# Expert row loads and result stores issued from SyncE's queue instead of GpSimd's

**Trace summary.** How to read it: one execution, slowest core, us unless ns; L and a number is a source line. 1 busy time by engine, 2 the same in 40 slices (tenths; PEclk the granted TensorE clock), 3 DMA queues, 4 the chain that set the end, 5 groups by cost and what they waited for, 6 DMA issues and landing times.

```text
span 1706.5 us, 24104 instructions
## 1 busy us (share of the span) xinstructions
PE 1259.5 (74%) x7112; PEld 675.8 (40%) x7198; DVE 1249.0 (73%) x4139; ACT 921.6 (54%) x2172; POOL 412.5 (24%) x578
## 2 busy tenths in 40 slices
PE   6988979887332334256678899977899879988877
PEld 2444544444111112031145656512465435655622
DVE  5988979988789999868655566677667756554563
ACT  2998988886354444412344566544344445544555
POOL 0111102002000000004555345365310162321151
PEclk7989989999755556557799999988899999998999
DMA  3020100100393000012312566433111234545420
GB/s 113 25 70 5 51 25 29 52 0 1 108 321 93 5 6 11 1 44 88 113 61 85 168 186 190 143 89 60 52 35 28 73 76 125 156 108 152 131 66 25
DMA packets 141387, 135.41 MB, mean 79 GB/s; under 512 B 75218, under 2 KB 114455, under 8 KB 141203
## 3 DMA queue, kind: packets, MB, share of 16 engines
q1 hardware_dynamic: 126185, 101.99, 20.5%
q0 software_dynamic: 13440, 31.48, 6.1%
q10 hardware_dynamic: 1632, 0.39, 0.1%
HBM read 95.96 MB, written 47.27 MB: 84 GB/s over the span
## 4 chain that ended last, share of the span: by engine, by line
PE 41%; DVE 36%; issue 7%; ACT 6%; DMA 3%; SPq 3%; another core or an unknown queue 2%; POOL 1%; DVEq 0%; ACTq 0%; POOLq 0%
PE PS L575 36%; DVE RA L1731 6%; DVE nmx L1486 6%; DVE RA L1735 4%; PE PS L571 4%; DVE RA L1289 4%; DVE RA L1292 3%; DMA RA<-wd 1%; SPq L2275 1%; DVE RB L1289 1%; DMA RA<-scr 1%; PE PS L942 1%; DVE RB L1292 1%; DVE RA L1454 1%
## 5 line engine op out<-in xcount | busy, mean ns | idle before, releaser
L575 PE MATMUL PS<-RA 125*128 125x512 bf16 (+6 forms) x2283 | 540.1, 347 | 112.5 <-DVE nmx L1486 66.4
L1486 DVE TENSOR_REDUCE nmx<-PS 128x1 f32<-128x512 f32 x512 | 347.1, 686 | 241.3 <-PE PS L575 215.2
L1927 ACT ACTIVATE RA<-PS 128x512 f32<-128x512 f32 x512 | 295.6, 598 | 250.3 <-PE PS L575 176.2
L575 PEld LDWEIGHTS PS<-RA 125*128 125x128 bf16 (+4 forms) x2368 | 231.7, 132 | 380.7 <-DVE nmx L1486 150.6
L575 PE MATMUL PS<-RA,Vs 128*32 128x512 f32 x1240 | 202.9, 650 | 3.4 <-ACT RA L1927 1.0
L2053 ACT ACTIVATE RA<-RA 128x8 f32<-128x8 f32 x511 | 107.5, 210 | 142.9 <-DVE RA L1731 142.7
L571 PE MATMUL PS<-ident,RB 128*128 128x128 f32 (+2 forms) x331 | 62.1, 332 | 158.5 <-DVE RB L1664 142.9
L1289 DVE TENSOR_SCALAR RA<-PS 128x1024 f32<-128x1024 f32 x96 | 117.0, 1219 | 22.1 <-PE PS L575 21.9
L1877 ACT ACTIVATE RA<-RA,nm 128x512 f32<-128x512 f32 x192 | 128.8, 725 | 1.1 <-POOL nm L2223 0.9
L1292 DVE CUSTOM_DVE_ANT_0 RA<-RA,RB 128x512 f32<-128x512 f32 x192 | 125.1, 689 | 3.3
L571 PE MATMUL PS<-ident,RA 128*128 128x128 f32 x768 | 108.2, 286 | 25.8 <-ACT RA L1883 17.4
(11 more groups left out here) (310 smaller groups left out, 2044.5 us busy)
## 6 DMA issues: line engine op xcount, KB each, us to landing
RA<-scr SPq DMA_DIRECT2D x288, 96.0 KB
RA<-wd SPq DMA_DIRECT2D x48, 384.0 KB
RA<-wd SPq DMA_DIRECT2D x96, 160.0 KB
xd<-Otok SPq DMA_DIRECT2D x36, 256.0 KB, 3.3
RA<-xd POOLq DMA_DIRECT2D x72, 128.0 KB, 3.7
scr<-parts SPq DMA_DIRECT2D x48, 128.0 KB
yd<-RB POOLq DMA_DIRECT2D x48, 128.0 KB, 3.2
wd<-in_L_ffn_W SPq DMA_DIRECT2D x2, 2048.0 KB, 14.8
```

What stands on the lines that cost most here:

```text
L575: return e.matmul(o, l, r, start=first, stop=last)
L1486: e.tensor_reduce(nmx[:, (g + lx) % 3, c:c + 1], bank[(6, 0)[i % 2]], AX.X, ALU.max, negate=True).then_inc(*ROWMAX.up(layer, n, i))
L1927: e.activation(chunk(layer, k, i), bank[(1, 5)[i % 2]], ACT.Exp).then_inc(*EXP.up(layer, k, i))
```

**Starting point.**

| what | value |
|---|---|
| median of 3 runs (lowest to highest) | 1709.62 us (1708.34 to 1714.84) |
| the profiled execution: its own time, its span | 1708.34 us, 1706.5 us |
| busy over the span | PE 74%, DVE 73%, ACT 54%, POOL 24% |
| chain that ended last | PE 41%, DVE 36%, issue 7%, ACT 6%, DMA 3%, SPq 3%, POOL 1% |
| 920 to 1040 us (experts, third layer) | PE 108.19 of 120 us, granted clock 0.96, DMA share 0.54 |
| 1040 to 1200 us (experts, then gathers) | PE 131.55 of 160 us, granted clock 0.93, DMA share 0.44 |
| 1450 to 1625 us (experts, fourth layer) | PE 153.81 of 175 us, granted clock 0.96, DMA share 0.48 |
| SyncE's queue, 1515 to 1570 us, waiting for PE | 2.7 us, 3 times |
| SyncE's queue, 940 to 1000 us, waiting for PE | 27.1 us, 13 times |
| SyncE's queue, 1000 to 1040 us, waiting for PE | 13.4 us, 6 times |
| row loads (page, DMA issues) | RA<-xd POOLq x72, 128.0 KB, 3.7 us to landing |

**Computes.**

```python
x = x + _L2_attn_ref(xn, ...) + _L2_ffn_ref(xn, ...)
...
x = x + _L3_attn_ref(xn, ...) + _L3_ffn_ref(xn, ...)

# _L2_ffn_ref: E = 32 experts, top 4, inner width 96
topk_w, topk_idx = jax.lax.top_k(probs, TOP_K)
combine = jnp.sum(jax.nn.one_hot(topk_idx, E, dtype=x.dtype) * topk_w[..., None], axis=1)
g = jnp.einsum('th,ehi->tei', x, w_gate)
u = jnp.einsum('th,ehi->tei', x, w_up)
act = jax.nn.silu(g) * u
eo = jnp.einsum('tei,eih->teh', act, w_down)
routed = jnp.einsum('te,teh->th', combine, eo)

# _L3_ffn_ref: E = 16 experts, top 2, inner width 256
for e in range(E):
    h = jax.nn.silu(xf @ W1[e] + b1[e]) * (xf @ W11[e] + b11[e])
    y = y + (h @ W2[e] + b2[e]) * gates[:, e, None]
```

**Change tried.** The row load (`rows`) and the store of an item's result (`down`) leave GpSimd's list of tasks and are put into SyncE's, with the same operands, waits and semaphores. On SyncE the store stands behind the weight load of a later item that the same task already issues. Number, size and layout of the transfers stay.

```diff
@@ pool_program
         def expert_step(lx, task):
             name, k = task[0], topk[lx]
-            nsh, G = len(shared[lx]), groups[lx]
-            if name == "rows":
-                r = task[1]
-                u = r // 2 % 4
-                pool.wait_ge(SCAT, lx, "all")
-                pool.wait_ge(XTURN, lx, nsh + (r - 7) // G)
-                e.dma_start(XG[:, u, :, :], xd[lx][128 * r:128 * r + 256, :].rearrange("(t p) d -> p t d", p=128)).then_inc(*XGIN[u].up(lx, r // 2))
-                XGIN[u].mark(lx, "all")
-            elif name == "down" and task[1] >= nsh:
-                i = task[1]
-                r = G * (i - nsh)
-                pool.wait_ge(YO_A, lx, i)
-                e.dma_start(yd[lx][128 * r:128 * r + 128 * G, :].rearrange("(t p) d -> p t d", p=128),
-                            YOs[lx][:, i % 6, :].rearrange("p (t d) -> p t d", d=128)).then_inc(*YOUT[i % 6].up(lx, i))
-                YOUT[i % 6].mark(lx, "all")
-            elif name == "gather":
+            if name == "gather":
@@ sp_program
         def expert_step(lx, task):
             name = task[0]
-            nsh = len(shared[lx])
-            if name == "down" and task[1] >= nsh:
+            nsh, G = len(shared[lx]), groups[lx]
+            if name == "rows":
+                r = task[1]
+                u = r // 2 % 4
+                sp.wait_ge(SCAT, lx, "all")
+                sp.wait_ge(XTURN, lx, nsh + (r - 7) // G)
+                e.dma_start(XG[:, u, :, :], xd[lx][128 * r:128 * r + 256, :].rearrange("(t p) d -> p t d", p=128)).then_inc(*XGIN[u].up(lx, r // 2))
+                XGIN[u].mark(lx, "all")
+            elif name == "down" and task[1] >= nsh:
                 i = task[1]
+                r = G * (i - nsh)
                 if i + ahead[lx] < items[lx]:
                     item_weights(lx, i + ahead[lx])
+                sp.wait_ge(YO_A, lx, i)
+                e.dma_start(yd[lx][128 * r:128 * r + 128 * G, :].rearrange("(t p) d -> p t d", p=128),
+                            YOs[lx][:, i % 6, :].rearrange("p (t d) -> p t d", d=128)).then_inc(*YOUT[i % 6].up(lx, i))
+                YOUT[i % 6].mark(lx, "all")
```

**Predicted.** The prediction took TensorE as the limit where the change acts, and added 10 us (fourth layer's late weights) and 8 us (third layer's experts) to 1709.6 us, giving 1728 us, with a range of 1705 to 1754 us.

**Outcome.** New time over old: 1.0053, so slower.

| | before | after |
|---|---|---|
| median us (lowest to highest), 20 runs each | 1708.41 (1700.19 to 1718.02) | 1719.47 (1710.33 to 1725.68) |
| ratio, 95% interval | | 1.0053 (1.0038 to 1.0067) |
| profiled execution: time, span | 1708.34, 1706.5 | 1711.19, 1709.2 |

The kernel is slower by 0.53%, about 9 us (0.0053 x 1708.41). The two profiled executions differ by less, 2.7 us of span: the single executions of one kernel scatter by 15 us and more, so the profiles show where queues fill and who waits, and the timed comparisons carry the sizes.

The account below looks back on a forecast made before the run.

Parts of the forecast that it names:

- GpSimd is off the path, relieving it gives nothing back: Where the change acts, GpSimd's row loads and stores, about 108 us, lie mostly between idle stretches; removing them returns next to nothing.
- SyncE gets 160 issues at 0.7 us: SyncE's queue takes the moved issues at the 0.7 us of its own loads of about this size, adding some 110 us.
- 10 us in the fourth layer, from 19 issues between 1515 and 1570 us less 2.7 us of slack: In that full stretch, 13 stores and about 6 row loads delay weights by about 10 us, which TensorE pays.
- 8 us in the third layer, where the addition nearly fills the queue: In its experts, 92 issues (64 us) meet 80 us of waiting; bursts behind six stack loads use up the lead: 8 us.
- The wait for ScalarE's copy is mostly hidden behind the weight issues: On SyncE, the moved store's wait for ScalarE's copy is mostly covered by weight issues in front; no size given.
- The way to the other side: Rings of five and six items absorb delays, stores issue more cheaply, GpSimd hands on sooner: 1704 us; no separate chance given.

**Why the direction was right and the size twice too large.**

**The main cause.** SyncE's queue of issues got 160 more, 0.43 to 0.46 us each, about 70 us of its time, and what the queue issues for TensorE, which limits these phases, comes later. The kernel became slower by 0.53% (interval 0.38 to 0.67%). Adding 160 idle small transfers to SyncE in the kernel before, with nothing moved, cost as much, 0.49% (0.25 to 0.72%), and cutting each moved transfer in two, with the same bytes, brought the cost to 2.15% (1.80 to 2.49%). That issues on this queue cost time is so shown. Moving only the fourth layer's 68 transfers cost 0.36% (0.23 to 0.49%), moving only the third layer's 92 cost 0.04% (-0.11 to 0.19%); so most of the cost comes with the fourth layer's.

The way from the queue to the end of the kernel is shown only in part. In the profiles the fourth layer's experts, from the first to the last of ScalarE's copies of their results, took 195.2 us before and 197.7 us after, and 197.7 us too with only this layer's transfers moved, at a granted clock of 0.97 each time. The stretch behind the last copy grew from 85.9 to 89.5 us, and why isn't known. The idle transfers reached the same total by other stretches: 5.9 us more in the third layer's experts (166.5 to 172.4 us), 3.4 us in the fourth's and none behind them. That they cost as much in all as the change is therefore partly chance.

The prediction's points in turn:

- *GpSimd is off the path, relieving it gives nothing back.* Held. Its busy time fell from 412.5 to 307.0 us, and nothing came back that outweighs the cost.
- *SyncE gets 160 issues at 0.7 us.* The count held, the price did not. It was taken from stack loads of SyncE's, 96 KB in 24 rows; the row loads (128 KB in 256 rows) and the stores took 0.46 and 0.43 us (medians), so 70 us were added and not 110.
- *10 us in the fourth layer, from 19 issues between 1515 and 1570 us less 2.7 us of slack.* The layer was right, the term too large by the price: with 0.43 us the same sum gives 19 x 0.43 - 2.7 = 5.5 us. The fourth layer's transfers alone cost 6.1 us (0.0036 x 1709; interval 3.9 to 8.4 us). That the two agree so well is in part luck: TensorE's waits for weights and rows in that stretch grew by only 1.2 us in the changed kernel (9.0 to 10.2 us) and by 3.8 us with this layer's transfers alone, and much of the added time appeared behind the experts.
- *8 us in the third layer, where the addition nearly fills the queue.* This is the step that failed. The queue did lose nearly all its idle time there (62.3 us of 140 before, 14.7 after), and TensorE's waits for rows of the changed kernel between 930 and 1120 us came to only 2.7 us, for weights to none (0.6 before). The third layer's transfers alone cost 0.7 us (0.0004 x 1709; interval -1.9 to 3.2 us). A queue that still waited 10% of the time kept up; that six items of weights and four pairs of rows in flight absorbed the bursts behind the stack loads fits this, but no run changed the number of items in flight. A nearly full queue was priced like an overfull one. The price of an issue had its part in this too: at 0.43 us the 92 issues add 40 us to the 80 us of idle time, not 64 us. Only with twice the issues, when the queue waited 3.9 us of 140, did rows cost TensorE 17.7 us between 930 and 1130 us.
- *The wait for ScalarE's copy is mostly hidden behind the weight issues.* Held where weight loads stand in front of the store: 1.4 us of such waits from 920 to 1060 us, 0.2 us from 1515 to 1570 us. The last items of each layer have none in front, and there SyncE waited 5.3 us (1060 to 1120 us) and 11.3 us (1570 to 1634 us). That this was not the main cost is shown by the idle transfers, which cost 0.49% with no such wait added, and by the kernel with the fourth layer's last six stores back on GpSimd: SyncE's waits for the copy fell from 18.3 to 6.6 us, and 0.51% of cost remained (0.33 to 0.69%). Issuing each store one item later took only 3.3 us of the 18.3 away, and its 0.39% (0.21 to 0.58%) leaves room for a small share of the wait.
- *The way to the other side: the rings absorb every delay, issues are cheaper, and GpSimd, freed from its waits, hands on its work sooner.* Issues were cheaper throughout, and in the third layer next to no delay came through, which is why the whole came out at half of the sum. In the fourth layer, where split stores of 1.4 us each fill the queue from 1515 to 1570 us before the change touches it, a cost came through. The gathers came no sooner: from the start of the last copy to that of the first gather it took 3.8 us before and 4.6 us after in the third layer, 3.2 and 5.7 us in the fourth.

Two things looked like causes and weren't borne out. Between the last copy of the fourth layer and the first gather the profile showed 2.5 us more after the change; putting its last six stores back on GpSimd took 2 us of this away and the time stayed 0.51% over before, though a gain of those 2 us could hide in the interval. And TensorE's new waits for row loads suggested that they were the delicate transfer; moved alone they cost 0.04% (-0.18 to 0.27%).

What stays open: TensorE's waits for transfers grew by 4.7 us in the profile of the changed kernel (19.6 against 14.9 us), and the timed cost is 9 us. These waits are no measure of the cost: with only the third layer's transfers moved they were 19.5 us as well, and the kernel was no slower by more than 0.19%. One profile per kernel, with executions that scatter by 15 us, can't say where the rest shows, nor what lengthens the stretch behind the last copy. The two layers' costs add up to 0.40% against 0.53% together, which their intervals allow; whether they add or grow together wasn't settled.

The Trainium skill, DMA: Bandwidth & Descriptors, section Issuing engines are not separate DMA queues, says that transfers started by ScalarE, SyncE or GpSimd end on the same 16 DMA engines, and that starting them from several engines saves only the sequencer's time, "which is usually small relative to the DMA itself". The first half fits this case: 3.2% of the DMA engines' time left the one queue and 3.6% came to the other. The second half holds for one transfer here (0.43 us of 3.1 us to landing); over 160 transfers it came to about 70 us of SyncE's queue, and the kernel was 9 us slower. The same page's section Issuing engine by pattern gives simple loads and stores to SyncE, and calls its path generally faster; the median landing was sooner here (3.7 to 3.2 us and 3.4 to 3.1 us), the worst was later, and the kernel was slower.

**What to carry to other kernels.**

A queue that issues transfers is a resource with a busy share of its own, though the profile does not list it among the busy engines: add up its issues by their durations in the stage in question, and set them against what it waits for others there. Price an issue by the nearest transfer in shape, not by the first at hand (0.35, 0.43, 0.7 and 1.4 us all stood in this queue). In the moved kernels here, added issues cost next to nothing where the queue still waited for others between its bursts (14.7 us of 140), and cost 0.36% of the time in the layer where it had been full for a part of the experts. The idle issues are a warning against taking this for a rule: they went with a longer stretch even where the queue still waited 24.6 us of 140.

**What the runs showed of the hardware.**

The moved transfers carry the same bytes in more packets on SyncE's queue. The DMA lines of the page, before and then after:

```profile
q1 hardware_dynamic: 126185, 101.99, 20.5%
q0 software_dynamic: 13440, 31.48, 6.1%
```

```profile
q1 hardware_dynamic: 163561, 119.83, 24.1%
q0 software_dynamic: 6528, 13.64, 2.9%
```

The 17.84 MB left GpSimd's queue with 6,912 packets, 43 a transfer, and appeared on SyncE's with 37,376, 234 a transfer, close to one for each row of 512 bytes (34,816 rows in all). Their share of the DMA engines' time hardly changed: 3.2% left the one queue and 3.6% came to the other.

The length of an issue of SyncE did not follow the number of rows: in the timeline after, stores of 128 rows in the fourth layer and of 256 rows in the third both took 0.42 us. Cut in two, the row loads took 0.44 us for 128 rows (0.46 for 256) and the fourth layer's stores 0.58 us for 64 rows, in the median.
